# Normalised rows kept as two half-precision parts, and gathered rows turned in eight half-precision blocks

**Trace summary.** The page is one execution under the profiler, slowest core; times in us unless marked ns, Lnnn a source line. Parts: engine busy times, 40 slices in busy tenths (PEclk is TensorE's granted clock), DMA queues, the critical chain, the costliest instruction groups (busy, mean ns, idle before and its releaser), DMA issues.

```text
span 665.9 us, 9397 instructions
## 1 busy us (share of the span) xinstructions
PE 559.0 (84%) x2673; PEld 304.7 (46%) x2674; DVE 344.9 (52%) x813; ACT 223.8 (34%) x423; POOL 267.1 (40%) x369
## 2 busy tenths in 40 slices
PE   5102399989996899898979899999999999999990
PEld 2001244334443444344445365665656666566650
DVE  0798549765598759776897423232222322223220
ACT  2661137594552336215640222121211212112110
POOL 2435531550526540661530424443444434444322
PEclk9656599979997999989979999999999999999995
DMA  7400694004000230005040344344443444434332
GB/s 276 150 0 1 218 397 159 0 33 157 17 0 1 76 115 0 1 0 214 1 173 0 127 139 88 67 78 79 67 86 67 79 79 68 89 63 79 63 44 36
DMA packets 31115, 56.45 MB, mean 85 GB/s; under 512 B 2280, under 2 KB 12776, under 8 KB 31088
## 3 DMA queue, kind: packets, MB, share of 16 engines
q0 software_dynamic: 8736, 20.45, 17.5%
q1 hardware_dynamic: 20768, 34.89, 14.5%
q10 hardware_dynamic: 1584, 0.79, 0.4%
HBM read 37.24 MB, written 18.87 MB: 84 GB/s over the span
## 4 chain that ended last, share of the span: by engine, by line
PE 65%; DVE 19%; POOL 5%; issue 3%; DMA 3%; ACT 3%; DVEq 0%; POOLq 0%; SPq 0%; ACTq 0%
PE ps L1244 21%; PE ps L1261 14%; PE ps L1166 12%; PE ps L1177 5%; PE ps L1189 2%; DVE junk L716 2%; PE ps L1127 2%; DVE room L800 2%; POOL room L437 2%; PE ps L1137 2%; PE ps L1253 2%; PE ps L1119 2%; DVE top L758 1%; DMA out<-room,ridx 1%; DVE st L809 1%
## 5 line engine op out<-in xcount | busy, mean ns | idle before, releaser
L1244 PE MATMUL ps<-w_sb,room 128*128 x936 | 146.0, 312 | 2.7 <-DVE room L999 2.7
L1166 PE MATMUL ps<-arena 128*128 128x512 f16 (+1 forms) x576 | 125.9, 379 | 0.6 <-DVE arena L862 0.4
L1244 PEld LDWEIGHTS ps<-w_sb,room 128*128 128x128 f16 x936 | 91.2, 98 | 68.8 <-issue 24.6
L1261 PE MATMUL ps<-arena,room 128*128 (+1 forms) x234 | 106.8, 593 | 0.0
L1177 PE MATMUL ps<-sw_sb,arena 128*128 128x512 f32 x192 | 93.5, 632 | 0.0
L635 ACT ACTIVATE room<-ps,scl 128x352 f32<-128x352 f32 x39 | 21.6, 555 | 212.6 <-PE ps L1244 212.6
L1077 DVE SCALAR_TENSOR_TENSOR room<-ps,scl,room 128x352 f32<-128x352 f32 x39 | 22.8, 583 | 132.4 <-ACT room L635 132.4
L1166 PEld LDWEIGHTS ps<-arena 128*128 128x128 f16 (+1 forms) x576 | 56.9, 100 | 69.0 <-issue 3.0
L486 POOL DMA_INDIRECT out<-room,ridx x39 | 62.5, 1603 | 63.2 <-DVE room L1086 60.4
L473 POOL DMA_INDIRECT room<-z_rows,gidx x39 | 40.9, 1049 | 60.1 <-PE ps L1189 57.6
L1086 DVE TENSOR_SCALAR room<-ps,room 128x512 f32<-128x512 f32 x39 | 29.3, 750 | 66.9 <-PE ps L1261 60.7
(11 more groups left out here) (197 smaller groups left out, 721.6 us busy)
## 6 DMA issues: line engine op xcount, KB each, us to landing
w_sb<-in_L_ffn_w SPq DMA_DIRECT2D x16, 704.0 KB, 7.4
arena<-in_x SPq DMA_DIRECT2D x4, 1024.0 KB, 9.5
z_rows<-room SPq DMA_DIRECT2D x4, 1024.0 KB, 4.4
out<-arena SPq DMA_DIRECT2D x4, 1024.0 KB, 6.1
arena<-in_L_ffn_w SPq DMA_DIRECT2D x8, 512.0 KB, 5.0
w_sb<-in_L_ffn_sw SPq DMA_DIRECT2D x2, 1408.0 KB, 9.9
arena<-in_L_ffn_w SPq DMA_DIRECT2D x8, 192.0 KB, 5.4
sw_sb<-in_L_ffn_sw SPq DMA_DIRECT2D x1, 1280.0 KB, 14.3
```

The lines of the kernel that those rows point to most:

```text
L1166: ins = pe.matmul(bank(HG0 + 2 * (c % 2) + a)[0:m], sw13_v[:, a, k, hw, c * P:c * P + m], zT[b % 2][:, hz, k, :], start=(k == 0 and hw == ...
L1244: ins = pe.matmul(bank(EH + 2 * par + a)[:, 0:FI], zgT[par][:, hz, k, :], w13_v[:, bass.ds(e + E * a, 1), k, hw, :].rearrange("p a i -> p ...
L1261: ins = pe.matmul(bank(EY + par), hgT[par][0:m, c, :], w2_v[0:m, bass.ds(e, 1), c, :].rearrange("p a n -> p (a n)"), start=(c == 0), stop= ...
```

**Starting point.**

| what | value |
|---|---|
| time, median of 3 runs | 666.98 us (666.59 to 668.47) |
| the profiled execution: its time, its span | 667.64 us, 665.9 us |
| store to `z_rows` (1024 KB), issue to landing, median of 4 | 4.4 us |
| residual store (1024 KB), median of 4 | 6.1 us |
| load of one expert matrix (704 KB), median of 16 | 7.4 us |
| load of x (1024 KB), median of 4 | 9.5 us |

**Reference program.**

```python
x = x + xattn(ctx, layernorm(x), Wq, Wk, gamma)   # x: 4 batches of 512 x 512
x = x + moe(layernorm(x), gate_w, w1, w3, w2, sw1, sw3, sw2)

def xattn(h, adj, Wq, Wk, gamma_raw):             # h: 512 x 128 a batch
    sim = sum over heads of (h Wq^T)(h Wk^T)^T, scaled
    threshold = 153rd largest of each row of sim
    A = sigmoid(sim) * (sim >= threshold)
    A = (A + A^T) / 2
    return (1 - gamma) * adj + gamma * A

def moe(z, ...):                                  # 2048 tokens, 8 experts of width 352, top 2
    w, idx = top 2 of softmax(z @ gate_w^T), renormalised
    y = sum of w * (silu(z @ w1[e]) * (z @ w3[e])) @ w2[e] over the two experts
    return y + (silu(z @ sw1) * (z @ sw3)) @ sw2
```

**Change tried.**

`z` stays in float32 in the room of `A`. ScalarE also writes its high part and GpSimd its low part, both half precision and side by side, into the room of `S`. This pair is what goes to `z_rows`, with the same bytes as before. The next batch's scores go into `S` after that store has landed. A gathered row then holds both parts. TensorE turns it as eight half-precision blocks, with a half-precision identity, and one ScalarE copy moves them all out of PSUM. VectorE's subtraction in each expert step is gone.

```diff
@@ -110,18 +110,21 @@
         z = A
+        zhl = in_room(0, NT * N).bitcast(F16).rearrange("p (t h n) -> p t h n", t=NT, h=2)
         c_in = in_room(2 * NT * N, NT * DC).rearrange("p (t d) -> p t d", t=NT)
...
 
-        zg = [in_room(i * DM, DM) for i in range(2)]
-        zgT = [in_room((2 + i) * DM, DM).bitcast(F16).rearrange("p (h k n) -> p h k n", h=2, k=KC) for i in range(2)]
+        zg = [in_room(i * DM, DM).bitcast(F16) for i in range(2)]
+        zgT_in = [in_room((2 + i) * DM, DM).bitcast(F16).rearrange("p (c n) -> p c n", n=P) for i in range(2)]
+        zgT = [v.rearrange("p (h k) n -> p h k n", h=2) for v in zgT_in]
         ysb = [in_room((4 + i) * DM, DM) for i in range(2)]
...
         ident = sb("ident", [P, P])
+        ident16 = in_arena(SPARE_AT, P // 2).bitcast(F16)
 
@@ -296,8 +299,9 @@
             for b in range(B):
-                sp.wait_ge(sm("z_done"), NT * (b + 1))
-                sp.dma_start(z_dram[b * N:(b + 1) * N].rearrange("(t p) n -> p t n", p=P), z).then_inc(sm("z_out"), 16)
+                sp.wait_ge(sm("zhl_low"), NT * (b + 1))
+                sp.dma_start(z_dram[b * N:(b + 1) * N].rearrange("(t p) n -> p t n", p=P),
+                             zhl.rearrange("p t h n -> p t (h n)")).then_inc(sm("z_out"), 16)
                 if b >= 1:
@@ -437,6 +441,12 @@
 
+            def low_rows(b):
+
+                for t in range(NT):
+                    gp.wait_ge(sm("zhl_high"), NT * b + t + 1)
+                    gp.tensor_tensor(zhl[:, t, 1, :], z[:, t, :], zhl[:, t, 0, :], ALU.subtract).then_inc(sm("zhl_low"), 1)
+
             for b in range(B + 1):
@@ -455,6 +465,7 @@
                         normed(b)
+                        low_rows(b)
 
@@ -530,7 +541,7 @@
                     if b:
-                        act.wait_ge(sm("masked"), NT * b)
+                        act.wait_ge(sm("z_out"), 16 * b)
                     act.wait_ge(sm("standard_set"), b + 1)
@@ -556,6 +567,12 @@
                     act.copy(zT[b % 2][:, 0, k, :], bank(k)).then_inc(sm("zT_high"), 1)
+
+            def high_rows(b):
+                for t in range(NT):
+                    act.wait_ge(sm("z_done"), NT * b + t + 1)
+                    act.wait_ge(sm("masked"), NT * (b + 1))
+                    act.copy(zhl[:, t, 0, :], z[:, t, :]).then_inc(sm("zhl_high"), 1)
 
@@ -605,6 +622,7 @@
             tanh(0)
+            high_rows(0)
             turn_z(0)
@@ -627,6 +645,7 @@
                 if b + 1 < B:
+                    high_rows(b + 1)
                     turn_z(b + 1)
@@ -636,7 +655,7 @@
                 act.wait_ge(sm("zg_turned"), j + 1)
-                act.copy(zgT[par][:, 0], bank(EZ).rearrange("p (k n) -> p k n", k=KC)).then_inc(sm("zgT_high"), 1)
+                act.copy(zgT_in[par], bank(EZ).bitcast(F16).rearrange("p (c n) -> p c n", n=P)).then_inc(sm("zgT_done"), 1)
 
@@ -659,6 +678,8 @@
 
+            act.wait_ge(sm("hg_done"), SC * B)
+            act.copy(ident16, ident[:]).then_inc(sm("ident16_made"), 1)
             zg_ev(0, 0)
@@ -993,11 +1014,6 @@
                 dve.scalar_tensor_tensor(rowid[:], placed[:, 0, :], -1.0, place[:, 0, :], ALU.add, ALU.add).then_inc(sm("rowid_made"), 1)
-
-            def low_row(j, par):
-                dve.wait_ge(sm("zgT_high"), j + 1)
-                dve.tensor_tensor(zgT[par][:, 1], bank(EZ).rearrange("p (k n) -> p k n", k=KC), zgT[par][:, 0],
-                                  ALU.subtract).then_inc(sm("zgT_done"), 1)
 
@@ -1033,8 +1049,6 @@
                             place_pairs()
-                        if b == B - 1 and s == STEPS - 1:
-                            low_row(0, 0)
                         add_y(b, s - SC)
@@ -1076,8 +1090,6 @@
                                              ALU.mult, ALU.mult).then_inc(sm("e_hg"), 1)
-                if reg or s + 1 < ET:
-                    low_row(s + 1, 1 - par)
                 if reg or s >= 2:
@@ -1185,8 +1197,9 @@
                 pe.wait_ge(sm(f"gathered{par}"), landed(j, par))
-                for k in range(KC):
-                    ins = pe.transpose(bank(EZ)[:, k * P:(k + 1) * P], zg[par][:, k * P:(k + 1) * P], ident[:])
+                for c in range(2 * KC):
+                    at = slice(c * P, (c + 1) * P)
+                    ins = pe.transpose(bank(EZ).bitcast(F16)[:, at], zg[par][:, at], ident16)
                 ins.then_inc(sm("zg_turned"), 1)
@@ -1227,6 +1240,7 @@
                         if s == STEPS - 2:
+                            pe.wait_ge(sm("ident16_made"), 1)
                             turn_rows(0, 0)
@@ -1309,7 +1323,7 @@
     args.append(nc.dram_tensor("out_0", ((TT + 1) * P, DM), F32, kind="ExternalOutput").ap())
-    args.append(nc.dram_tensor("z_rows", (TT * P, DM), F32, kind="Internal").ap())
+    args.append(nc.dram_tensor("z_rows", (TT * P, 2 * DM), F16, kind="Internal").ap())
     build(nc, *args)
```

**Forecast.** The prediction took TensorE to set the pace in the expert loop and to pass on delays in the attention stages. It summed 667 - 1 + 9 + 6 + 1 = 682 us, 8 in 10 between 674 and 689.

**Effect.** New time over old: 1.0323, so slower.

The changed kernel took 689.16 us (median of 4 runs, 686.63 to 690.66); the kernel before took 667.73 us beside it (median of 4 runs, of which one took 2074.67 us and is left out of the ratio; the others took 666.59 to 668.47 us). The ratio is 1.0323, with a 95% interval of 1.028 to 1.0366: slower, by about 21 us. The profiled execution took 690.66 us, with a span of 688.9 us.

A forecast was written before the change was run, and what follows sets the result against it.

The forecast's parts named there:

- terms of delay: Attention stages: +9 us for the first store, +6 us for the later x, +1 us for ScalarE's casts.
- The expert loop gains about 1 us: Expert loop: TensorE sets the pace, only the turning counts; eight blocks take about 0.45 us against 0.48, 39 x 0.03 us.
- The first store lands near 106 us and costs 9 us: Batch 0's store to z_rows, issued at 98.34 behind sixteen expert loads, delays the next score copies from 96.90: +9 us.
- TensorE's idle time at the end of the stages: Attention stages: TensorE already idles near their end (slices 9, 13, 18), so the score delay passes through in full, +9 us.
- The later x costs 3 us at batch 2 and 3 us at batch 3: SyncE issues the next x behind the delayed store, so VectorE's halving starts late for batches 2 and 3: +3 us each.
- the halving: VectorE's step 3 us after its wait for x until 241.19; starts late for batches 2 and 3, +3 us each.
- GpSimd's four subtractions: Low parts of the split rows, 1.27 us each, delaying the store to z_rows by about 5 us.
- The casts cost 1 us at the crowded end of the first stage: First attention stage: ScalarE's added casts at its crowded end cost +1 us.
- What the change adds lies in the four attention stages: Whole kernel: all added delay (9, 6 and 1 us) falls in the attention stages; the expert loop gains about 1 us.

**Why the prediction named the right side and came out too low.**

The prediction was 682 us, 674 to 689; the direction held and each of its terms of delay came out within 2 us, but the sum lacked a term of about 6 us. The kernel went from 667.73 to 689.16 us (ratio 1.0323). The main cause is the first store of normalised rows: the split rows lie where the next scores go, so ScalarE had to wait for a store that SyncE had queued behind sixteen weight loads. Put alone into the kernel before, this wait made it 676.95 us, 1.0154 of before (1.0113 to 1.0195). Two more waits, with products at a lower clock behind them, make most of the rest: on the half-precision identity and on a later load of x. With all three taken away by order alone, and all added work left in, the changed kernel took 667.95 us, 1.0032 of before (1.0003 to 1.0061).

- **The expert loop gains about 1 us: right that little changes, wrong in its 1 us.** The prediction held that TensorE paces the loop, that VectorE's freed 0.68 us a step is worth nothing, and that eight half-precision blocks cost what four float32 blocks did. The 39 steps took 289.52 us before and 289.46 us after; from the first product of the blocks to the first of the hidden part it was 0.43 us before and 0.45 us after, and between their first weight loads 0.48 and 0.54 us. The gain was nil, and not 0.03 us a step.
- **The first store lands near 106 us and costs 9 us: right in cause and within 2 us in size, wrong in the way it reached TensorE.** ScalarE's scores moved from 96.90 to 107.64, and the stretch to the next turn of z grew by 10.64 us. The prediction passed the delay through TensorE's idle time at the end of the stages, naming the slices 9, 13 and 18 of the page (the eighteenth reads 9, and the dip is in the seventeenth, at 8). That idle time grew only from 3.48 to 4.75 us. The new stand, 6.84 us, lies in the middle of the stage: VectorE's product for the next hidden chunk stood in its order behind the first counting of the late scores (112.74, behind a counting that began at 110.60). The other 2.5 us went with work at a lower granted clock: the 72 products behind the stand took 17.36 us at 0.91, the 72 ahead of it 15.70 us at 1.00, and the turn of `A` took 3.67 us at 0.50 and not 2.56 us at 0.75. Issued eight loads sooner, the store cost nothing there: that stretch took 76.21 us, 76.25 us before the change. The Trainium skill says in "DMA: Bandwidth & Descriptors", section "Queues, rings and completion order", that each DMA engine takes a ring's descriptors in order. The trace is in keeping with it: the store behind up to four loads in flight took 9.3 us to land, where the median of all four stores was 5.2 us. The DMA engines' busy share was 1.00 from 91.0 to 106.7, so the sharing of these engines could have delayed the store too, and no run tells the two apart.
- **The later x costs 3 us at batch 2 and 3 us at batch 3: right as a sum, wrong in its parts.** For the halving of batch 2 that stretch lost 5.94 us, for that of batch 3 it lost nothing (71.93 and 71.80 us), though VectorE waited 4.93 and 3.97 us for x. The prediction looked at the halving. It laid a store 5 us later to GpSimd's four subtractions; at batch 1 the store left 9.8 us after the normalised rows were ready (at 168.24 and 158.47), of which 4.5 us were ScalarE's casts standing behind squarings of expert weights, until 163.01. Measured from the turn of z, the load of x went out 5.1 us later for batch 2 and 2.9 us later for batch 3. At batch 3 the halving had waited 2.07 us for ScalarE's scores anyway, and the late statistics ended in that slack: it began 8.9 us after the shared expert's first products before and 9.0 us after. At batch 2 something else stood behind x in VectorE's order: the norm of the expert weights, which TensorE needs within its second chunk (a stand of 4.00 us, 0.25 us before) and GpSimd ahead of the scores. With the residual store issued first the stand was 0.25 us again and the kernel 1.0283 of before (1.023 to 1.0336). About 2.5 us of that stretch then remained, in 26 down products that took 14.71 us at a granted clock of 0.83 and not 12.21 us at 1.00. With all three waits gone they took 12.36 us, and with the first wait alone in the kernel before 12.21 us; why the clock fell no run settles.
- **The casts cost 1 us at the crowded end of the first stage: near in the changed kernel, not shown to be the casts alone.** The copies behind them held the next projection 0.54 us longer in the changed kernel. With all three waits gone they held it 1.35 us longer, and the projection then took 1.59 us more at a granted clock of 0.55. No run takes out the casts and leaves the rest.
- **"What the change adds lies in the four attention stages": this step failed.** The sum had no term for the new wait ahead of the expert steps, behind all four attention stages. The diff makes TensorE wait for a half-precision identity, which ScalarE writes after everything else of the last batch. It takes 0.28 us but stood behind two weight splittings that wait for VectorE. TensorE stood 4.12 us where it had stood 1.52 us for the gather, and then ran twelve products in 8.17 us and not 5.51 us, at a granted clock of 0.66. The stretch lost 6.56 us, about 5.6 us of it by this wait; 1.2 us came from products at a lower clock some 60 us ahead of it, and no run shows why. With the copy moved ahead of those splittings the kernel took 682.98 us, 1.0261 of before (1.0214 to 1.0308), and the stretch was back at 75.61 us (75.58 us before), those earlier products too being fast in that run. The Trainium skill has the rule in "PSUM — Partial Sum Buffer", section "Engine vs sequencer instructions": the queues of ScalarE, VectorE and GpSimd are strict FIFO. The trace agrees: the identity began at 390.18, as the splitting ahead of it came to its end (388.81 and 1.47 us).

**What to carry to other kernels.**

When a buffer is laid over another one, ask which queue frees it: here a wait moved from a VectorE mask, long done, to a store that stood behind sixteen loads, and that alone was 10 us. Put a new small constant where its engine has nothing queued ahead of it, and read a new wait in a diff together with all that stands before its producer in program order. A wait that ends on a slack one line away may cost nothing, while an unrelated operation behind it in the same queue pays in full: look at what follows the waiting instruction, not only at its own result.

**What the runs showed of the hardware that was not expected.**

- A longer stand of TensorE can cost its added length again. After 4.12 us without a product the next twelve float32 products took 8.17 us at a granted clock of 0.66, between the two levels of 1.2 and 2.4 GHz on average; after stands of 1.40 to 1.52 us the same products took 5.51 to 5.56 us at 1.00. The price is not fixed: with only the first store moved, a stand of 4.13 us was followed by 6.71 us at 0.79.
- Turning in half precision did not save TensorE time: eight blocks of 128 columns took 0.45 us to the next product behind them, four float32 blocks of the same bytes 0.43 us.
- ScalarE moved 1,024 half-precision columns out of PSUM in 1.00 us where 512 float32 columns, cast to half precision, took 0.58 us: the bytes read were the same, and the time rose with the elements, or with the bytes written, which doubled too; no run separates these.
